# VectorE's order in a gather: flags two half steps ahead, row numbers read in a block

### What does this kernel compute?

```python
support = x @ weight
msgs = edge_val[:, None] * support[edge_col]              # 200000 edges
agg = jax.ops.segment_sum(msgs, edge_row, num_segments=6250)
return jax.nn.relu(agg + bias + x)
```

### What was edited?

VectorE sets the flags of half steps 0 and 1 ahead of the loop. In half step s it reads the eight row numbers of s into eight registers, then sets the flags of s+2, then does the eight additions of s. Before, it set the flags of s+1 and read each row number directly ahead of its addition.

```diff
+            def places(s):
+                return [dve.value_load(dest_i[0:1, g:g + 1], min_val=0, max_val=NB) for g in range(s * HALF, s * HALF + HALF)]
+
-            def carry_on(s):
+            def carry_on(s, where):
                 for q in range(UNITS):
                     for t in range(2):
                         g = s * HALF + q * 2 + t
-                        where = dve.value_load(dest_i[0:1, g:g + 1], min_val=0, max_val=NB)
-                        there = R[:, ds(where, 1), :].rearrange("p a d -> p (a d)")
+                        there = R[:, ds(where[q * 2 + t], 1), :].rearrange("p a d -> p (a d)")
                         if g:
                             dve.wait_ge(carried, g)
                         if t == 0:
@@
             dve.wait_ge(iota_done, 1)
             select(0)
+            select(1)
@@
             for s in range(STEPS_G):
-                if s + 1 < STEPS_G:
-                    select(s + 1)
-                carry_on(s)
+                where = places(s)
+                if s + 2 < STEPS_G:
+                    select(s + 2)
+                carry_on(s, where)
```

### What does the profiler show before the change?

How to read it: one execution, slowest core, us unless ns; L and a number is a source line. 1 busy time by engine, 2 the same in 40 slices (tenths; PEclk the granted TensorE clock), 3 DMA queues, 4 the chain that set the end, 5 groups by cost and what they waited for, 6 DMA issues and landing times.

```text
span 3504.4 us, 46784 instructions
## 1 busy us (share of the span) xinstructions
PE 2619.3 (75%) x10870; PEld 1965.3 (56%) x10870; DVE 2346.6 (67%) x5310; ACT 1259.6 (36%) x2681; POOL 2220.5 (63%) x2110
## 2 busy tenths in 40 slices
PE   5888888677777787687687687687687654888886
PEld 2677676545454455455465455455455433776775
DVE  7999999655555656655755755755755646878863
ACT  0111111055454344344344344344344423444532
POOL 2355555577777777777777776777777743454552
PEclk9666666589898798888788799798798855999998
DMA  3111110154545445435435435435434386555545
GB/s 124 38 34 34 34 34 26 21 136 118 124 116 122 107 116 128 112 109 125 111 109 124 112 109 121 113 109 122 113 103 115 110 176 226 125 125 128 116 88 115
DMA packets 418877, 370.29 MB, mean 106 GB/s; under 512 B 248649, under 2 KB 357233, under 8 KB 418257
## 3 DMA queue, kind: packets, MB, share of 16 engines
q0 software_dynamic: 105424, 247.55, 28.2%
q1 hardware_dynamic: 304720, 110.37, 13.5%
q10 hardware_dynamic: 8496, 9.75, 0.8%
HBM read 299.09 MB, written 74.81 MB: 107 GB/s over the span
## 4 chain that ended last, share of the span: by engine, by line
PE 26%; DVE 19%; issue 10%; POOL 8%; DMA 7%; DVEq 6%; ACT 3%; SPq 1%; POOLq 0%; ACTq 0%
PE ps L927 8%; POOL rows L764 7%; DVE R L1564 7%; PE ps L1001 5%; PE ps L993 5%; DVEq L1558 5%; PE ps L1051 4%; DMA total<-y_w,zt 2%; DMA rows<-support,t_dst 2%; ACT hot L1241 2%; PE ps L961 1%; DVEq L1564 1%; DVE attnT L1624 1%; DVE is_low L1551 1%; PE ps L944 1%
## 5 line engine op out<-in xcount | busy, mean ns | idle before, releaser
L764 POOL DMA_INDIRECT rows<-support,t_dst x1624 | 1593.4, 981 | 565.2 <-issue 448.8
L927 PE MATMUL ps<-rows,hot 128*128 128x256 f32 x3248 | 952.3, 451 | 480.3 <-ACT hot L1241 335.6
L1564 DVE TENSOR_TENSOR R<-R,ps 128x256 f32 x1624 | 682.2, 420 | 813.9 <-DVE R L1564 472.2
L927 PEld LDWEIGHTS ps<-rows,hot 128*128 128x128 f32 x3248 | 714.1, 228 | 708.6 <-ACT hot L1241 374.7
L1241 ACT ACTIVATE hot<-is_low,t_w 128x128 f32<-128x128 bf16 x1624 | 693.2, 511 | 589.1 <-DVE is_low L1551 587.5
L738 POOL DMA_INDIRECT slots<-rec,st_pos x224 | 322.1, 1438 | 343.7 <-issue 197.0
L871 PE MATMUL ps<-spread,piece 128*104 128x96 bf16 x1568 | 306.1, 372 | 53.6 <-DVE spread L1473 53.6
L871 PEld LDWEIGHTS ps<-spread,piece 128*104 128x104 bf16 x1568 | 301.5, 286 | 64.2 <-DVE spread L1473 34.1
L808 POOL DMA_INDIRECT total<-y_w,zt x105 | 167.5, 1595 | 241.3 <-DMA total<-y_w,zt 176.1
L1051 PE MATMUL ps<-w_all,h_s 128*128 x1260 | 180.5, 294 | 35.9 <-DVE h_s L1888 35.5
L1051 PEld LDWEIGHTS ps<-w_all,h_s 128*128 128x128 f32 x1260 | 164.2, 195 | 62.6 <-issue 59.2
(11 more groups left out here) (262 smaller groups left out, 3286.6 us busy)
## 6 DMA issues: line engine op xcount, KB each, us to landing
rows<-support,t_dst POOLq DMA_INDIRECT x1624, 2.8
zt<-routed SPq DMA_DIRECT2D x105, 134.0 KB, 2.2
xa<-in_x SPq DMA_DIRECT2D x24, 512.0 KB
out<-total SPq DMA_DIRECT2D x1, 6250.0 KB, 22.1
xin<-in_x SPq DMA_DIRECT2D x12, 512.0 KB
support<-sup_sb ACTq DMA_DIRECT2D x12, 512.0 KB, 3.0
xf<-in_x SPq DMA_DIRECT2D x12, 512.0 KB
xnb<-xb SPq DMA_DIRECT2D x12, 512.0 KB, 3.5
```

Of the source, the lines that this page charges most:

```text
L764: pool.indirect_dma_start(out=rows[h][:, j, :], out_offset=None, in_=support, in_offset=bass.IndirectOffsetOnAxis(ap=t_dst[a][:, col:col + ...
L927: last = pe.matmul(ps[q][:, t * D:(t + 1) * D], lhsT=hot[h][:, q * 2 + t, :], rhs=rows[h][:, q * 2 + t, :], start=True, stop=True)
L1564: dve.tensor_tensor(out=there, in0=there, in1=ps[q][:, t * D:(t + 1) * D], op=ALU.add).then_inc(carried, 1)
```

### What were the times without the change?

| what | before |
|---|---|
| median of 3 runs | 3506.7 us (3503.94 to 3507.34) |
| the profiled execution: its own time, span | 3506.17 us, 3504.4 us |
| busy shares PE, DVE, ACT, POOL | 75%, 67%, 36%, 63% |
| L764 gathers on POOL, x1624 | 1593.4 us busy, 565.2 us idle before them |
| L1564 additions on DVE, x1624 | 682.2 us busy, 813.9 us idle before them |
| L1551 flags on DVE, x203 | 137.7 us busy, 0.9 us idle before them |
| L1241 scaling on ACT, x1624 | 693.2 us busy, 589.1 us idle, of it 587.5 us until the flags |
| L927 products on PE, x3248 | 952.3 us busy, 480.3 us idle, of it 335.6 us until `hot` |

### What was expected?

The prediction took GpSimd's row gathers to pace the gather, so at most about 110 us could be won. Earlier flags would give 65 us and the block of reads come out about even: 3440 us, range 3400 to 3500 us.

### Faster or slower?

The kernel now needs 8.3% more time.

The changed kernel takes 3796.35 us (median of 8 runs, 3794.1 to 3796.83) against 3505.32 us before (8 runs as well): 291 us slower, a ratio of 1.0828 with a 95% interval of 1.0816 to 1.0840. The profiled execution took 3800.39 us, with a span of 3798.7 us.

A forecast was written before the change was run, and what follows sets the result against it.

The forecast's parts named there:

- A block of eight reads costs 1.8 us, even with what it saves: Head of each half step on VectorE: eight reads cost about 1.8 us, closer additions save 1.6 us, about even.
- The saving: VectorE's eight additions of a half step: they come closer by about 0.2 us each, 1.6 us.
- A little is won where the block hides behind a long instruction: VectorE's block of reads: a little time won behind a long instruction or a wait for TensorE; no size given.
- GpSimd's gathers pace the stage, and 112.4 us are to be had: Gather, 697.0 to 2850.6 us: paced by GpSimd's 1624 row gathers; its 112.4 us idle caps the gain at about 110.
- the 2040 us that the prediction gave GpSimd alone: Gather: GpSimd's time without its idle waits, some 2040 us or 1.26 us a gather, untouched by the change.
- Flags two ahead take 5 us off each period, 65 us in all: Attention part, periods of 12 half steps: flags, scaling and part of a wait leave the chain, 13 x 5 = 65 us.
- The other side: Additions keep their spacing: block adds 12.6 us a period less 5 won, 13 times, ending near 3600 us; slower 0.09.

### Why was the prediction wrong?

**The cause of the slowdown.** The eight reads in a block cost it. With the block alone the kernel took 3828.28 us, 323 us more than before; with the flags two ahead alone it took 3485.28 us, 20 us less; with both, 3796.35 us. A row number read right behind another one takes VectorE's queue 0.61 us in which VectorE does nothing, and VectorE's idle time ahead of the flags rose from 0.9 to 887.2 us, while that ahead of the additions fell only by 592.9 us.

**"A block of eight reads costs 1.8 us, even with what it saves": wrong, and this is the step that failed.** The prediction took the 0.19 us that the chain of waits showed between two additions for a whole read. That was the register piece alone. A read also has a load of 0.30 us (the view of its line in the kernel before: median 300 ns, 1624 times), which ran beside the 0.42 us addition ahead of it and so was on no chain. In the block seven of the eight reads have only another read ahead of them, and these seven took 4.28 us, 0.61 us each. Where the prediction has 1.8 us for a block, VectorE stood 886.3 us more ahead of the flags, which is 4.4 us for each of the 203 half steps. The saving was sized well enough: additions came 0.23 us closer (0.56 us apart against 0.79 on average), against the 0.2 us said.

The idle rows give the balance. Of the 592.9 us that VectorE stood less ahead of its additions, 313.4 us are less waiting for TensorE (320.3 us before, 6.9 us after), and the other 279.5 us, 1.4 us a half step, are the closer additions. So the block cost VectorE 886.3 less 279.5, or 606.8 us, 3.0 us a half step. Of this 313.4 us went into time in which VectorE had waited for TensorE before, and 293.4 us are left, with 294.3 us measured between the two spans. This is bookkeeping of one profiled execution of each kernel. That the block is the cause is shown by the kernel with the block alone.

The Trainium skill, in DMA: Bandwidth & Descriptors, section "Latency and other measured facts", gives `tensor_load` a floor of about 600 ns and adds that the compiler unrolls fourfold to spread it. The trace agrees with that floor if it is taken for a whole read, 0.61 us; the load piece by itself took 0.30 us. Reads in a row spread nothing here: each of the seven took 0.61 us.

**"A little is won where the block hides behind a long instruction": right in some places, but far too little to make the block even.** In the changed kernel the block ran beside the 3.35 us reciprocal of the attention work, and VectorE then stood 1.59 us ahead of the flags, not 4.5:

```profile
1284.05 3.35 DVE L1624 RECIPROCAL attnT<-attnT 128x512 f32<-128x512 f32 x1
1289.00 0.69 DVE L1551 TENSOR_TENSOR is_low<-iota_x,t_low 128x1024 bf16<-128x1024 bf16 x1 [1.59 <-issue]
```

Behind the 1.23 us addition of a bias to h at 2065.06 us it stood 3.71 us. Behind the 1.22 us addition to `xn` nothing was hidden (chain of waits):

```profile
2035.39 1.15 DVE xn L1712
2036.57 0.98 DVEq L1555
2037.59 0.19 DVEq L1555
```

There the program makes VectorE wait by a semaphore for the end of that addition, so the first load began only behind it. That load took 0.98 us and the next one 0.50, and VectorE stood 5.83 us.

**"GpSimd's gathers pace the stage, and 112.4 us are to be had": right as a bound before the change, but it hid how near VectorE was.** In the attention part VectorE was the limit for much of each period, so it had no room for 3.0 us more a half step. GpSimd's idle time grew to 444.9 us. With one row number read for all eight additions the kernel took 3432.05 us and its gathers started within 2083.2 us (697.1 to 2780.3 us), near the 2040 us that the prediction gave GpSimd alone, so the pace of the gathers was a fair floor.

**"Flags two ahead take 5 us off each period, 65 us in all": right in direction, too large in size, because one wait was left out.** Alone they gave 20 us. TensorE's wait for the scaled flags fell from 335.6 to 114.9 us, but its wait for the additions rose from 19.7 to 170.0 us. The four PSUM banks are free again only when VectorE has added what they hold, and those additions still stand behind the normalisation in VectorE's program. In the kernel before, TensorE's long stretch of attention products began at 1494.51 us and one period later at 1624.39 us; with the flags alone it began at 1492.16 and 1620.59 us. So a period fell from 129.88 to 128.43 us, by 1.45 us and not 5, and 13 times that is 19 us.

**The other side.** The prediction priced a slower end near 3600 us, for the case that the additions kept their spacing. They did not keep it (0.56 us apart against 0.79), and the end was slower all the same, because eight reads cost far more than the 1.8 us that both cases used.

### What carries over to other kernels?

Read a register value right behind an instruction that keeps the same engine busy, one at a time, so that its load runs beside that instruction, and with no wait for that instruction's end in between. A block of reads hides only as much as the one instruction ahead of it is long: with 0.42 us ahead VectorE stood 4.5 us, with 3.35 us ahead 1.59 us. Before moving an instruction, look up all of its pieces by its line: the chain of waits shows only the piece that was exposed where it stood, not what it costs elsewhere. And when a wait is taken away, look which wait ends next on the same engine; here the PSUM banks took back most of what the earlier flags gave.

### What was not expected of the hardware?

Eight reads of neighbouring values, with no wait between them, ran strictly one after another at 0.61 us each, while one read between two additions moved them apart by only 0.23 us. Additions whose row comes from a register read anew were 0.56 us apart, and additions that share one row number 0.45 us. Some loads were long: the longest of the changed kernel took 1468 ns where the median is 301; why, no run here tests.
